# Expert tiles woven into the shared expert's units, router logits moved behind the first unit, expert rows added by gathering DMAs

## What was changed

- The order of stages is a list, ORDER. After the `down` of unit 7, each tile is cut into a "turn" (transposes of the tile before and of this one) and an "expert" stage (down of the tile before, gate and up of this one), and one of these follows each `gate`, `up` or `down` stage, from unit 8 to unit 34.
- Expert tiles have PSUM banks of their own (one for gate, one for up, transposes and down); `gate` and `up` of the shared units have one bank each, where they had two. The rings of the split shared weights and hidden values have two slots, where they had three.
- The expert's down product is made of three fp32r products, 9 matmuls for 6 passes of fp32 before; for that ScalarE and VectorE split `ed_raw` and the transposed hidden values of each tile.
- The logits come after `up` of unit 0. Routing steps stand at units 3 to 7, and the index product also carries each slot's routing weight (78 columns where there were 39). ScalarE scales a tile's rows by that weight.
- The rows are added to `y` by DMAs that gather and add, four blocks at a time; `y` lies in `x1T`. ScalarE normalises, where VectorE did.

```diff
-    PREFIX_AT, INDEX_AT = 4, 8
+    RAW, HALVES = 3, 3
+    PREFIX_AT, INDEX_AT, FIRST_TILE_AT, STATS_AT = 3, 7, 9, 37
...
+    def order():
+
+        stages, waiting = [], []
+        for n in range(NU):
+            for kind, m in (("gate", n), ("up", n), ("down", n - 1)):
+                if m >= 0:
+                    stages.append((kind, m))
+                if n == FIRST_TILE_AT - 1 and kind == "down":
+                    stages += [("turn", -1), ("expert", -1)]
+                    waiting = [(stage, i) for i in range(TILES) for stage in ("turn", "expert")]
+                elif waiting:
+                    stages.append(waiting.pop(0))
+        return stages + waiting + [("down", NU - 1)]
...
-        gate_ps = [bank(f"gate_ps{i}") for i in range(2)]
-        up_ps = [bank(f"up_ps{i}") for i in range(2)]
+        gate_ps, up_ps, e_gate_ps, e_up_ps = bank("gate_ps"), bank("up_ps"), bank("e_gate_ps"), bank("e_up_ps")
...
+            def add_rows(blocks):
+
+                for t, added in enumerate((row0_added, row1_added)):
+                    for b in blocks:
...
+                        pool.indirect_dma_start(y_block(b), None, slots_dram, bass.IndirectOffsetOnAxis(ap=slot_i[:, at:at + 1], axis=0),
+                                                compute_op=ALU.add).then_inc(added[b % 4], 16)
...
+                if stage == "turn":
+                    if n >= 0:
+                        split_hT(n)
+                    if n + 1 < TILES:
+                        split_xe(n + 1)
+                        if n < 0:
+                            split_expert(0, 0)
+                        split_expert(n + 1, 1)
+                if stage == "expert":
+                    if n >= 0:
+                        copy_row(n)
+                    if n + 1 < TILES:
+                        split_expert_down(n + 1)
+                        silu_expert(n + 1)
+                    if n + 2 < TILES:
+                        split_expert(n + 2, 0)
...
-                for u in range(DK):
-                    last = nc.tensor.matmul(down_ps[i % 2][:, :], e_hT[0:DN[u], i % 2, u * P:(u + 1) * P], ed_raw[0:DN[u], i % 2, u * H:(u + 1) * H],
-                                            start=(u == 0), stop=(u == DK - 1))
+                for u in range(DK):
+                    hh, hl = (t[0:DN[u], u * P:(u + 1) * P] for t in (eT_hi, eT_lo))
+                    dh, dl = ed_hi[0:DN[u], u, :], ed_lo[0:DN[u], u, :]
+                    nc.tensor.matmul(e_up_ps[:, :], hl, dh, start=(u == 0), stop=False)
+                    nc.tensor.matmul(e_up_ps[:, :], hh, dl, start=False, stop=False)
+                    last = nc.tensor.matmul(e_up_ps[:, :], hh, dh, start=False, stop=(u == DK - 1))
...
+            for stage, n in ORDER:
+                if stage == "gate":
+                    if n == PREFIX_AT:
+                        count_before()
+                    if n == INDEX_AT:
+                        index_tokens()
+                    gate(n)
+                if stage == "up":
+                    up(n)
+                    if n == 0:
+                        router()
+                if stage == "down":
+                    down(n)
+                if stage == "turn":
+                    if n >= 0:
+                        transpose_h(n)
+                    if n + 1 < TILES:
+                        transpose_xe(n + 1)
+                if stage == "expert":
+                    if n >= 0:
+                        expert_down(n)
+                    if n + 1 < TILES:
+                        expert_gate_up(n + 1)
```

More of the change, by code:

```diff
@@ L708, in ffn_phase @@
         step128 = tables[:, C_STEP:C_STEP + TILES]
[L710 to L713, removed]
+        onehot_lane = e_raw[:, 0:PAIRS * P].rearrange("p (i n) -> p i n", n=P)
+        scratch = rows[:, :, :].rearrange("p a n -> p (a n)")
+        onehot_row = [t[:, 0:NB * 2 * TILES].rearrange("p (b a n) -> p b a n", a=2, n=TILES) for t in (ed_raw, scratch)]
+        above = scratch[:, 0:PAIRS * (TILES - 1)].rearrange("p (i n) -> p i n", n=TILES - 1)
         wide = scratch[:, 0:E * NB].rearrange("p (e n) -> p e n", n=NB)
@@ L781, in load_y @@
             def load_y(tt):
[L782 to L798, removed]
@@ L800, in load_expert_down, with load_expert @@
-            def load_expert_down(i, expert):
-                if i >= 2:
-                    sp.wait_ge(ed_mm, i - 1)
+                view = x1T[:, :, tt * TN:(tt + 1) * TN]
+                sp.wait_ge(x_lo_made, KT * (tt + 1))
+                sp.wait_ge(logit_mm, 1)
+                sp.dma_start(view, x1_dram[tt * TN:(tt + 1) * TN, :].rearrange("(b p) n -> p b n", p=P)).then_inc(y_loaded[tt], 16)
+            def load_expert(i, half):
+                hh = 2 * i + half
+                if hh >= HALVES:
+                    sp.wait_ge(e_lo_made, hh - HALVES + 1)
+                src = We_gu[bass.ds(experts[i], 1), half * HK * P:(half + 1) * HK * P, :].rearrange("o (k p) n -> p (o k) n", p=P)
+                sp.dma_start(raw_half(i, half), src).then_inc(e_loaded[hh % HALVES], 16)
@@ L815, in store_out, with next_expert @@
                 sp.dma_start(out[b * P:(b + 1) * P, :], y_block(b)).then_inc(stored, 16)
+            def next_expert(i):
+                if i < TILES:
+                    experts[i] = sp.value_load(expert_i[0:1, i:i + 1], min_val=0, max_val=E - 1)
+            experts = {}
             sp.dma_start(r_raw[:, :, :], W_router_gate.rearrange("(k p) n -> p k n", p=P)).then_inc(router_loaded, 16)
[L818 to L821, removed]
+            load_raw(1)
@@ L822, in _ @@
+            load_wd(0)
+            load_wd(1)
+            load_raw(2)
             sp.dma_start(tables[:, :], ident_in).then_inc(tables_loaded, 16)
             sp.dma_start(index8[:, :], index_in).then_inc(tables_loaded, 16)
[L824 to L856, removed]
+            for stage, n in ORDER:
+                if stage == "up" and n + RAW < NU:
+                    sp.wait_ge(gu_lo_made, n + 1)
+                    load_raw(n + RAW)
+                if stage == "up" and n == 0:
+                    sp.wait_ge(wd_lo_made, 1)
+                    load_wd(2)
+                if stage == "down" and n + 3 < NU:
+                    sp.wait_ge(wd_lo_made, n + 2)
+                    load_wd(n + 3)
+                if stage == "down" and n % UN == 3:
+                    load_y(n // UN)
+                if stage == "gate" and n == INDEX_AT:
+                    sp.wait_ge(routed, 2)
+                    next_expert(0)
+                    next_expert(1)
+                    for i, half in ((0, 0), (0, 1), (1, 0)):
+                        load_expert(i, half)
+                    load_expert_down(0)
+                if stage == "turn" and n + 2 < TILES:
+                    load_expert(n + 2, 1)
+                if stage == "expert":
+                    if n >= 0:
+                        store_rows(n)
+                    next_expert(n + 3)
+                    if n + 3 < TILES:
+                        load_expert(n + 3, 0)
+                    if n + 2 < TILES:
+                        load_expert_down(n + 2)
+                if stage == "gate" and n > STATS_AT + 1:
+                    for b in range(2 * (n - STATS_AT - 2), 2 * (n - STATS_AT - 1)):
+                        store_out(b)
@@ L857, in _ @@
+            for b in range(2 * (NU - STATS_AT - 2), NB):
                 store_out(b)
@@ L877, in _ @@
                 pool.wait_ge(rows_stored[s], 16 * ((TILES + 1 - s) // 2))
[L879 to L885 removed]
+            def add_rows(blocks):
+                for t, added in enumerate((row0_added, row1_added)):
+                    for b in blocks:
+                        if t:
+                            pool.wait_ge(row0_added[b % 4], 16 * (b // 4 + 1))
+                        elif b < NB - BT:
+                            pool.wait_ge(evacuated, b + 1)
+                        else:
+                            pool.wait_ge(y_loaded[NT - 1], 16)
+                        if b >= 4:
+                            pool.wait_ge(added[b % 4], 16 * (b // 4))
+                        at = t * NB + b
+                        pool.indirect_dma_start(y_block(b), None, slots_dram, bass.IndirectOffsetOnAxis(ap=slot_i[:, at:at + 1], axis=0),
+                                                compute_op=ALU.add).then_inc(added[b % 4], 16)
             def rstd_of(b):
@@ L892, in rstd_of @@
                 nc.gpsimd.tensor_tensor(rstd[:, b % 2, 0:1], rstd[:, b % 2, 1:2], half[:, :], ALU.pow).then_inc(y_rstd, 1)
-            gather(0)
-            gather(1)
-            for tt in range(NT):
-                for b in range(BT * tt + 2, min(NB, BT * tt + 6)):
-                    gather(b)
-                for b in range(BT * tt, BT * tt + BT):
-                    rstd_of(b)
+                pool.wait_ge(y_rstd, b + 1)
+                nc.gpsimd.tensor_scalar(rstd[:, b % 2, 2:3], mv[:, b % 2, 0:1], rstd[:, b % 2, 0:1], -1.0, ALU.mult, ALU.mult).then_inc(y_shift, 1)
```

(274 more changed lines are left out.)

338 lines of the change are left out of this document (116 added, 222 removed).

## What the kernel has to compute

```python
logits = x @ W_router.T
probs = softmax(logits)
rw, sel = top_k(probs, 2)
combine = zeros((T, 8)).at[arange(T)[:, None], sel].add(rw)
sh = silu_and_mul(x @ Ws_gate_up, 1408) @ Ws_down
shared_out = sh * sigmoid(x @ W_sgate.T)
gu = einsum('th,ehi->eti', x, We_gate_up)      # 8 experts, inner width 352
h = silu_and_mul(gu, 352)
eo = einsum('eti,eih->eth', h, We_down)
sparse_out = einsum('eth,te->th', eo, combine)
x = layernorm(x + shared_out + sparse_out)
```

## Baseline

| | before |
|---|---|
| median of 3 runs | 1138.63 us |
| the profiled execution | 1138.86 us |
| its span | 1137.0 us |
| TensorE busy | 1074.6 us (95%) |
| VectorE busy | 707.5 us (62%) |
| ScalarE busy | 560.8 us (49%) |
| GpSimd busy | 387.2 us (34%) |

### Profiler output for the unedited kernel

How to read it: one execution, slowest core, us unless ns; L and a number is a source line. 1 busy time by engine, 2 the same in 40 slices (tenths; PEclk the granted TensorE clock), 3 DMA queues, 4 the chain that set the end, 5 groups by cost and what they waited for, 6 DMA issues and landing times.

```text
span 1137.0 us, 19461 instructions
## 1 busy us (share of the span) xinstructions
PE 1074.6 (95%) x7063; PEld 853.6 (75%) x7063; DVE 707.5 (62%) x1100; ACT 560.8 (49%) x1191; POOL 387.2 (34%) x529
## 2 busy tenths in 40 slices
PE   4899999999999869999899999999999999999995
PEld 3677777777777649888777777777777888888884
DVE  4887778777777741574455555556554575465465
ACT  4566666666666631332366656656653343343330
POOL 4677886787777610000011110111102221011012
PEclk8999999999999965998999999999999999999998
DMA  6111112111120014232789999999987384175132
GB/s 196 50 30 30 31 30 53 37 30 31 30 58 22 20 54 131 84 94 74 256 303 361 361 345 351 362 360 362 363 272 231 113 248 122 47 237 164 54 111 74
DMA packets 123710, 175.78 MB, mean 155 GB/s; under 512 B 10624, under 2 KB 64256, under 8 KB 123616
## 3 DMA queue, kind: packets, MB, share of 16 engines
q1 hardware_dynamic: 117936, 155.92, 42.1%
q0 software_dynamic: 5680, 18.62, 5.1%
HBM read 155.90 MB, written 18.61 MB: 153 GB/s over the span
## 4 chain that ended last, share of the span: by engine, by line
PE 55%; DVE 4%; DMA 1%; issue 1%; ACT 1%; SPq 0%; POOLq 0%; POOL 0%; DVEq 0%; ACTq 0%
PE down_ps L1362 9%; PE gate_ps L1302 3%; PE gate_ps L1303 3%; PE gate_ps L1304 3%; PE up_ps L1304 3%; PE up_ps L1303 3%; PE up_ps L1302 3%; PE down_ps L1318 3%; PE down_ps L1320 3%; PE down_ps L1319 3%; PE gate_ps L1343 3%; PE up_ps L1261 2%; PE gate_ps L1344 2%; PE gate_ps L1345 2%; PE up_ps L1343 2%; PE up_ps L1345 2%
## 5 line engine op out<-in xcount | busy, mean ns | idle before, releaser
L874 POOL DMA_INDIRECT rows<-x_dram,token_i x39 | 37.8, 970 | 364.2 <-PE gate_ps L1329 257.2
L1175 DVE TENSOR_TENSOR gu_lo<-e_raw,gu_hi 128x1408 fp32r<-128x1408 f32 x78 | 126.6, 1623 | 53.7 <-ACT gu_hi L945 53.1
L316 ACT ACTIVATE prob<-score_ps,nbias 128x256 f32<-128x256 f32 x256 | 119.8, 477 | 8.9 <-DVE nbias L412 8.6
L945 ACT CAST gu_hi<-e_raw 128x1408 fp32r<-128x1408 f32 x78 | 106.6, 1366 | 34.3 <-DMA e_raw<-in_We_gu 31.7
L256 POOL TENSOR_TENSOR probT<-probT,masks 128x256 f32<-128x256 f32 x128 | 97.3, 781 | 64.7 <-DVE probT L433 64.6
L1362 PE MATMUL down_ps<-ed_raw,y 128*128 128x512 f32 (+1 forms) x234 | 106.9, 593 | 0.6 <-ACT y L965 0.6
L1123 DVE TENSOR_TENSOR work<-work,up_ps 128x512 f32<-128x512 f32 x44 | 30.2, 687 | 115.3 <-PE up_ps L1304 111.1
L412 DVE TENSOR_REDUCE nbias<-score_ps 128x2 f32<-128x512 f32 x128 | 88.5, 691 | 4.4
L925 ACT ACTIVATE work<-gate_ps 128x512 f32<-128x512 f32 x44 | 26.3, 598 | 119.6 <-PE gate_ps L1304 119.5
L324 ACT COPY probT<-probT_ps 128x512 f32<-128x512 f32 x64 | 37.6, 587 | 91.1 <-PE probT_ps L540 91.1
L506 PE MATMUL proj_ps<-wqkv_lo,xT_hi 128*128 128x512 f32 x180 | 78.7, 437 | 0.0
(11 more groups left out here) (204 smaller groups left out, 2866.3 us busy)
## 6 DMA issues: line engine op xcount, KB each, us to landing
e_raw<-in_We_gu SPq DMA_DIRECT2D x78, 704.0 KB
ed_raw<-in_We_down SPq DMA_DIRECT2D x39, 512.0 KB
raw_ring<-in_Ws_gu SPq DMA_DIRECT2D x58, 256.0 KB
wd_raw<-in_Ws_down SPq DMA_DIRECT2D x44, 256.0 KB, 3.8
expert_rows<-rows SPq DMA_DIRECT2D x39, 256.0 KB
gu_raw<-in_Ws_gu SPq DMA_DIRECT2D x30, 256.0 KB
ed_raw<-in_We_down SPq DMA_DIRECT2D x39, 192.0 KB
xT_in<-in_xT SPq DMA_DIRECT2D x16, 256.0 KB, 2.8
```

The costliest lines, as they stand in the source:

```text
L316: nc.scalar.activation(prob[:, g % 2, h, :], score_ps[:, h, 0:2 * P], ACT.Exp, bias=nbias[:, s % 2, head:head + 1], scale=1.0, accum_out=r ...
L945: nc.scalar.copy(e_hi[:, part, :], src).then_inc(e_hi_made, 1)
L1175: nc.vector.tensor_tensor(e_lo[:, part, :], src, e_hi[:, part, :].bitcast(FP32), ALU.subtract).then_inc(e_lo_made, 1)
```

## A guess before measuring

The prediction took TensorE to bound the kernel wherever the change acts. Its terms, 1138.6 - 21 - 9 + 1 + 3 - 1, gave about 1111 us; it put the likeliest case at 1109 us, range 1096 to 1124.

## Timing with the edit

The edit hardly moved the run time (-0.44%).

The kernel takes 1133.27 us (median of 12 runs, 1129.11 to 1136.41) where the one before takes 1137.89 us (12 runs, 1133.43 to 1142.37). The ratio is 0.9956, 95% interval 0.994 to 0.9972: faster by about 5 us, where 29 were forecast. The profiled execution took 1130.08 us.

What follows compares the result with a forecast made beforehand.

Steps and rivals of the forecast that it cites:

- term for new waits: Expert tiles' splits on ScalarE and VectorE, with fewer buffers: 3 us of waits in all, 2 at most from late gathering adds.
- The down product saves 21 us.: Each tile's expert down: nine fp32r matmuls, about 2.04 us, replace six fp32 passes, 2.58 us; 0.54 us times 39.
- Interleaving returns 9 us of waits.: Expert-stage entry and the stretch behind it: dense stages cover each chain, returning some 9 us of idle and lower clock.
- The way to slower: In-order ScalarE and VectorE queues hold TensorE over 0.8 us per tile, 31 us, ending about 1142 us; slower: chance 0.06.
- The router gives nothing.: Router behind unit 0: some 4 us saved, taken back by unit 0's later start and a slow gate behind the router.
- The wider index product adds 1 us.: Index product, made wider: costs 1 us more.
- the prediction's own sum: Whole kernel: 1138.6 - 21 - 9 + 1 + 3 - 1 (shorter tail), given as about 1111 us.

## Afterwards

### Why the prediction was wrong

The forecast was 1109 us with a range from 1096 to 1124; the kernel took 1133.27 us. It had the direction right and the size wrong by a factor of six. The direction held with some luck: about 5 us of the gain came from the index product, which was forecast as a loss.

**The main cause** is the price of an adding gather on GpSimd. The expert rows are added to `y` by 32 indirect DMAs with an add, and each keeps GpSimd for 1.85 us from issue to issue, against 1.25 us for a plain one. Reciprocal deviations for the layernorm stand behind eight of them in GpSimd's order; ScalarE's normalisation waits for these (12.8 us at the longest), and the silu that frees the single PSUM bank of the shared gate waits behind the normalisation. TensorE idles 8.8 and 3.1 us and runs part of the next gate at the lower clock each time (2.0 and 1.5 us more): 15.4 us in all. With the add left out of the DMAs alone, so that rows are copied over `y`, the kernel took 1116.59 us, 17 us less, and both waits were gone. Splitting the adding gathers into fours between the deviations and doing the statistics a unit later gained only about 7 us (1125.51 us), since 32 x 1.85 = 59 us of issues then ended last. Interleaving had its part in this, as it put the gathers behind the last tile, now at 1027 us where it was 863 before; no run moved that.

The step of the prediction that failed first is its term for new waits: "3 us of waits in all, and 2 at most where gathering adds end late". It priced the splits on ScalarE and VectorE and looked at when the adds *end*; it gave no price to their *issue*, and the waits behind the issues, with the slow gates that follow, came to 15.4 us. The trace before had 0.95 us for most of the plain gathers of the same rows, and none that adds, so the price of the add was not to be read there; that deviations stand behind eight issues in GpSimd's order was to be read from the change.

The Trainium skill, "DMA: Bandwidth & Descriptors", section "SWDGE vs HWDGE vs iDMA", says that accumulating DMAs can be issued from GpSimd only, where software computes their descriptors; by that rule the issue can't move to another queue, and in this trace all 32 stand on GpSimd. With the add they keep it busy for 1.54 us, without for 0.95. The same page of the Trainium skill, section "Anatomy of one DMA — SWDGE (gpsimd) path", calls descriptor generation small beside the fixed cost of completion; here the measurement decides otherwise, as 59 us of issues set the end of the run in which they were spread.

Point by point for the rest:

- *The down product saves 21 us.* Nearly right. Nine fp32r matmuls take 2.06 us at the first tile and 2.11 us on average where the fp32 ones took 2.58; with plain fp32 put back alone the kernel was 18 us slower. The Trainium skill, "FP8 and Floating Point Precision", section "TensorE Precision Notes", gives true fp32 four passes; the trace is near that, with 0.86 us for a 512-column fp32 matmul and 0.23 us for an fp32r one.
- *Interleaving returns 9 us of waits.* Wrong. At the entry into the interleaved stretch TensorE idles 5.6 us where it idled 3.9 before, with some 2 us of lower clock behind it as before. The first tile's turn (its transposes) and its expert stage (gate and up) follow each other directly there, with nothing to cover the splits between them; that this is the reason is argued, not shown by a run. Inside the stretch the waits did go: TensorE idles 1.3 of the 445 us from 548 to 993, and before it idled 4.5 of 273. But a tile takes 6.92 us there, 0.34 less than the 7.26 before, where the down product alone is worth 18/39 = 0.46. So interleaving cost about 0.1 us for each tile, 5 us, in place of returning any. The steps of the shared matmuls show it: 12 of them take 2.79 us between the tiles' stages where 2.72 is usual.
- *The way to slower, TensorE waiting over 0.8 us for each tile,* did not come, by the same 1.3 us.
- *The router gives nothing.* Right. It took 23.6 us for 27.3 and fell to the lower clock on the way; unit 0 starts 2.1 us later, and its first gate and the gate behind the router are slow.
- *The wider index product adds 1 us.* Wrong, in the other direction: 7.07 us for 10.56, at a clock of 1.00 throughout, and the gate behind it kept that clock, which is worth another 1.8 us.

The profiled executions can be added up by stretch, with 0.227 us taken off for each shared matmul. Up to the first tile, 5 us came off where 1 more was forecast. The tiles gave 17 us where 29 were forecast; the entry accounts for 8 of these 12 and the down product for 3. What follows the last tile takes 14 us more where 1 was forecast. That makes 9 us gained for 27. The medians lie only 5 us apart, 4 closer than these two executions, and the forecast of 1109 us was 2.6 below the prediction's own sum of 1111.6, without a reason given.

### What to carry to other kernels

Price a DMA on both ends: its landing, and the time that its issue takes on the engine that issues it, above all where that engine also computes small values that others wait for. If work moves into the issuing queue of an engine that is 34% busy on average, look at that queue in the stretch where it acts: 59 us of issues, with the deviations between them, had to fit between the store of the last tile's rows at 1027 us and TensorE's last matmul at 1116. And a single buffer (one gate bank here) behind an in-order engine passes that engine's waits on to the bottleneck, which pays again in its clock.

### What the runs showed of the hardware

Most indirect DMAs that add took GpSimd 1.54 us, most plain ones of the same rows 0.95 us. The add also brought more packets to its queue:

```profile
q0 software_dynamic: 7728, 18.62, 7.0%
```
```profile
q0 software_dynamic: 5680, 18.62, 4.8%
```

The first line is the changed kernel's (packets, MB, share of 16 engines), the second that with plain gathers: 2048 packets more for the same bytes, 64 for each of 32 gathers. Whether these make the issue longer was not tried.

TensorE's granted clock differed among three products of small matmuls. The index product of 78 columns ran its 7.07 us at 1.00. The one of 39 columns before ran its first 33 matmuls, 3.65 us, at 1.00 and the rest at 0.50. The changed kernel's router, of 9 columns, ran at 1.00 for its first 3.25 us and at 0.52 in the 20 us behind them.
